# Batched conditional residual matmuls in fp32: coefficients spread and turned on the chip, the opening's products split at the low part, and the order of the opening written anew

## The chip, the cores and the metric

The kernel runs on one core of a Trainium2 chip. The metric is the device time of one execution in microseconds (us). Three runs of the kernel before took 391.84, 392.59 and 393.45 us; the median is 392.59.

## What is computed

```python
# x (8, 256, 1024), coeff (8,), mask (8, 1024, 1024) int32 of ones,
# W (1024, 1024), bias (1024,), weight (8, 1024, 1024), ids (8,), one weight matrix for each batch
sign = 2 * mask - 1
x = x + einsum('bsi,oi->bso', x, W) + bias + einsum('bsi,bio->bso', x, sign) * coeff[:, None, None]
x = x + einsum('bsi,boi->bso', x, weight[ids])
```

The kernel folds the first line into one product for each batch, with the matrix M = transpose(W + 1) + coeff * sign (the added 1 on the diagonal is the residual), and calls its result h. The second line is h times the transpose of (w + 1), where w is the batch's weight matrix.

## The kernel before

**Tiles.** There are B = 8 batches, and K = 8 blocks of 128 input rows in each. A chunk is one block of one batch: a 128x1024 piece of the mask (512 KB), which becomes a 128x1024 piece of M. There are 64 chunks. A unit is 128 output rows of a batch's w (512 KB, fetched by four DMAs), and there are 64 of those too.

**Precision.** TensorE multiplies in fp32r, a rounded form of fp32. So every factor is split into a high part (the rounded value) and a low part (what is left), and each product is made of three matmuls: high by high, high by low, low by high. Transposes are matmuls against the 128x128 identity `ident`.

**The way of a chunk n.** SP fetches the mask (`load_mask`). ScalarE (ACT) turns it into signs (`sign`). VectorE (DVE) adds WT and the scaled signs (`add_sum`, L795), ACT rounds the sum to M_hi (`round_M`, L624), DVE takes the rest M_lo (`rest_M`, L803), and TensorE (PE) does 24 matmuls of 256 columns (`first`, by `product`, L469). WT[k] comes from W's own block: DMA, diagonal added by GpSimd (POOL, L387), eight transposes on PE (`turn_W`, L443), copy by ACT (`copy_WT`, L604).

**The way of a unit g.** DMA (`load_unit`), diagonal by POOL (`add_diagonal`, L372), transposed in place by DVE (`turn_w`, L811), rounded by ACT (`round_w`, L639), rest by DVE or, for the units of `is_pooled`, by POOL (`rest_w`, L180). `second(b, t)` is 24 matmuls of 512 columns (L540). Before `second(b, 0)` and `second(b, 2)` PE waits (`wait_w`) for the low parts of the first and of the last four of batch b's units.

**The way of x and h.** x arrives in halves of a batch, is transposed on PE (`turn_x`, L464) for batches 0 to 2, rounded by ACT (`round_x`, L649), and its rest is taken by DVE (`rest_x`, L820). After a batch's eight chunks ACT and DVE make h_hi and h_lo from the sums with the bias (`round_h`, L663, and `rest_h`, L831).

**The opening.** Batches 0 and 1 are woven into each other: `OPENING` lists their 16 chunks, numbered n = 0 to 15. For batch 1 only four of a chunk's eight output blocks find room among the accumulators at first; the other four come later, from stored parts (`rest(k)`, 12 matmuls), into `turn_ps`. Each engine has its own queue of instructions, written out by hand up to chunk 15 (and a few steps on), and semaphores join them. From chunk 16 (`OPEN`) on, one loop writes the rest. An engine works its queue in order, so a step that waits holds all behind it. SP issues nearly all DMAs in order, and a `load_mask` or `load_unit` that waits for its buffer holds those behind it.

**What the change touches.** `coeffs` holds the eight coefficients on all 128 partitions. They come by one DMA with a broadcast source (L295); `add_sum` needs them. `keep_busy` (L426) is dummy transposes on PE before its first work. In the opening `first(n)` waits for M_lo and x_lo before any of its matmuls:

```python
pe.wait_ge(M_done, n + 1)
products(b, k, M_hi_place(b, k)[0], M_lo_place(b, k)[0]).then_inc(first_done, 1)
```

Only chunks 0, 1 and 3 (`HIGH_FIRST`) do their eight high-by-high matmuls ahead of that wait.

## Time and profile before

| | |
|---|---|
| median of 3 runs | 392.59 us (391.84 to 393.45) |
| the profiled execution | 391.91 us |
| its span in the trace | 390.1 us |
| TensorE busy (matmul) | 380.9 us, 98% |
| VectorE busy | 346.9 us, 89% |
| ScalarE busy | 258.2 us, 66% |
| GpSimd busy | 84.9 us, 22% |
| DMA | 88.59 MB, mean 227 GB/s |

The span is what the trace covers; the time of the execution is 1.8 us longer. Busy shares are of the span. Matmuls are pipelined: a group of 8 counts from its first start to its last end, so two groups overlap by a tenth of a microsecond or two.

### The profile page before, as it was taken

The page shows a single profiled execution, that of the slowest core. Times are in us where ns is not written, and L with a number is a line of the kernel's source. Part 1 is how long each engine was busy: PE and PEld are TensorE (multiplying, and loading weights), DVE is VectorE, ACT ScalarE, POOL GpSimd, SP SyncE. Part 2 cuts the span into 40 slices and gives each one's busy share as a digit, 9 for nine tenths or more (in the row PEclk, how much of TensorE's full clock was granted, in tenths as well). Part 3 has the DMA queues.
Part 4 walks back from the last instruction along what each step waited for, and adds up shares of the span by engine and source line. Part 5 has one row for each costly group of instructions (what it writes and reads, how often), then busy time and mean ns, then how long its engine had stood idle before and what let it go on. Part 6 is the DMA issues. An engine that isn't in the chain of part 4 may idle for free.

```text
span 390.1 us, 7300 instructions
## 1 busy us (share of the span) xinstructions
PE 380.9 (98%) x2455; PEld 347.8 (89%) x2455; DVE 346.9 (89%) x339; ACT 258.2 (66%) x321; POOL 84.9 (22%) x95
## 2 busy tenths in 40 slices
PE   8999999999999999999999999999999999999996
PEld 8989899888899999999999999999999999999885
DVE  0889999889999999999999999999999999998930
ACT  3998797655676765686576767667665785755521
POOL 1111253642022130403004030312004030131000
PEclk9999999999999999999999999999999999999999
DMA  7999976788978999798998889788978789545411
GB/s 246 373 347 303 269 244 182 223 246 243 285 176 233 246 267 251 200 243 238 255 232 218 259 246 250 200 238 249 256 195 255 227 237 254 156 136 164 136 54 54
DMA packets 104408, 88.59 MB, mean 227 GB/s; under 512 B 49586, under 2 KB 90546, under 8 KB 104370
## 3 DMA queue, kind: packets, MB, share of 16 engines
q1 hardware_dynamic: 99618, 79.21, 75.1%
q10 hardware_dynamic: 4752, 8.92, 6.4%
q8 instruction: 19, 0.31, 0.3%
q14 instruction: 19, 0.16, 0.1%
HBM read 79.70 MB, written 8.39 MB: 226 GB/s over the span
## 4 chain that ended last, share of the span: by engine, by line
PE 84%; DVE 6%; DMA 4%; ACT 2%; issue 1%; POOL 1%; SPq 0%; ACTq 0%; POOLq 0%
PE second_ps L540 39%; PE first_ps L469 36%; PE turn_ps L469 3%; PE first_ps L540 3%; DMA natural<-in_mask_Bx4096x_ik_dram 3%; DMA masks<-in_mask_Bx4096x_ik_dram 2%; PE first_ps L426 1%; PE second_ps L469 1%; DVE M_lo L803 1%; DVE masks L795 1%; DVE h_lo L803 1%; DVE natural L795 1%; POOL w_lo_left L180 1%; DVE natural L811 1%; DVE h_lo L820 1%
## 5 line engine op out<-in xcount | busy, mean ns | idle before, releaser
L469 PE MATMUL first_ps<-x_lo,M_hi 128*128 128x256 f32 x416 | 115.5, 283 | 0.8 <-DVE M_lo L803 0.8
L469 PE MATMUL first_ps<-x_hi,M_hi 128*128 128x256 f32 x416 | 115.6, 283 | 0.3 <-ACT M_hi L624 0.3
L469 PE MATMUL first_ps<-x_hi,M_lo 128*128 128x256 f32 x416 | 115.6, 283 | 0.2 <-DVE M_lo L803 0.2
L624 ACT CAST M_hi<-masks 128x1024 fp32r<-128x1024 f32 (+1 forms) x57 | 57.5, 1010 | 67.2 <-DVE masks L795 54.8
L795 DVE SCALAR_TENSOR_TENSOR masks<-masks,coeffs,WT 128x1024 f32<-128x1024 f32 x60 | 77.6, 1295 | 15.3 <-ACT WT L604 9.1
L372 POOL TENSOR_TENSOR natural<-natural,ident 32x128 f32<-32x128 f32 x62 | 37.4, 603 | 200.1 <-DVE masks L795 159.0
L469 PEld LDWEIGHTS first_ps<-x_lo,M_hi 128*128 128x128 f32 x416 | 78.7, 192 | 2.0 <-DVE M_lo L803 1.0
L469 PEld LDWEIGHTS first_ps<-x_hi,M_hi 128*128 128x128 f32 x416 | 78.7, 192 | 1.5 <-ACT M_hi L624 0.5
L469 PEld LDWEIGHTS first_ps<-x_hi,M_lo 128*128 128x128 f32 x416 | 78.7, 192 | 0.5 <-DVE M_lo L803 0.4
L811 DVE STREAM_TRANSPOSE natural<-natural 128x1024 f32<-128x1024 f32 x62 | 76.3, 1235 | 1.2 <-POOL natural L372 1.0
L803 DVE TENSOR_TENSOR M_lo<-masks,M_hi 128x1024 fp32r<-128x1024 f32 (+1 forms) x57 | 68.3, 1198 | 2.6 <-ACT M_hi L624 2.6
L609 ACT ACTIVATE masks<-masks 128x1024 f32<-128x1024 int32 x60 | 62.7, 1055 | 5.7 <-DMA masks<-in_mask_Bx4096x_ik_dram 5.2
L540 PE MATMUL second_ps<-w_hi_right,h_lo 128*128 128x512 f32 x112 | 43.7, 390 | 0.0
L540 PE MATMUL second_ps<-w_hi_left,h_lo 128*128 128x512 f32 x112 | 43.7, 390 | 0.0
L540 PE MATMUL second_ps<-w_hi_left,h_hi 128*128 128x512 f32 x112 | 43.7, 390 | 0.0
L540 PE MATMUL second_ps<-w_hi_right,h_hi 128*128 128x512 f32 x112 | 43.7, 390 | 0.0
L540 PE MATMUL second_ps<-w_lo_left,h_hi 128*128 128x512 f32 x112 | 43.6, 389 | 0.0
L540 PE MATMUL second_ps<-w_lo_right,h_hi 128*128 128x512 f32 x112 | 43.6, 389 | 0.0
L639 ACT CAST w_hi_right<-natural 128x1024 fp32r<-128x1024 f32 x32 | 33.4, 1052 | 10.5 <-PE turn_ps L469 4.2
L639 ACT CAST w_hi_left<-natural 128x1024 fp32r<-128x1024 f32 x30 | 31.5, 1050 | 12.8 <-DVE natural L811 11.6
L180 DVE TENSOR_TENSOR w_lo_right<-natural,w_hi_right 128x1024 fp32r<-128x1024 f32 x24 | 32.3, 1344 | 2.7 <-ACT w_hi_right L639 2.7
L180 DVE TENSOR_TENSOR w_lo_left<-natural,w_hi_left 128x1024 fp32r<-128x1024 f32 x23 | 29.2, 1269 | 0.3 <-ACT w_hi_left L639 0.2
(97 smaller groups left out, 570.6 us busy)
## 6 DMA issues: line engine op xcount, KB each, us to landing
natural<-in_L_cond_weight_dram SPq DMA_DIRECT2D x248, 128.0 KB, 3.4
masks<-in_mask_Bx4096x_ik_dram SPq DMA_DIRECT2D x59, 512.0 KB, 5.0
out_dram<-out_sb ACTq DMA_DIRECT2D x32, 256.0 KB, 3.4
x_nat<-in_x_dram SPq DMA_DIRECT2D x160, 32.0 KB, 3.1
W_nat<-in_L_cond_W_dram SPq DMA_DIRECT2D x8, 512.0 KB, 8.4
x_nat<-in_x_dram SPq DMA_DIRECT2D x4, 512.0 KB, 5.7
natural<-in_mask_Bx4096x_ik_dram SPq DMA_DIRECT2D x4, 512.0 KB, 9.6
natural<-in_x_dram SPq DMA_DIRECT2D x2, 512.0 KB, 7.7
```

The source lines that it names most:

```text
L180: return engine.tensor_tensor(w_part(w_lo, g), turned_unit(g), w_part(w_hi, g).bitcast(F32), ALU.subtract)
L372: nc.gpsimd.tensor_tensor(diag, diag, ones, ALU.add).then_inc(w_diag_added, 1)
L426: nc.tensor.transpose(first_ps[:, 0, :P], ident[:, :], ident[:, :])
L469: return nc.tensor.matmul(acc(b, u), left, right, start=(k == 0 and u % 2 == 0 and j == begins), stop=(k == K - 1 and u % 2 == 1 and j == ...
L540: done = nc.tensor.matmul(out_ps(b, t), left, right, start=(u == 0 and j == 0), stop=(u == K - 1 and j == 2))
L609: nc.scalar.activation(tile.bitcast(F32), tile, ACT.Copy, scale=2.0, bias=-1.0).then_inc(sign_done, 1)
L624: done = nc.scalar.copy(part.rearrange("p u (a j) -> p a u j", j=SQ), whole[:, :, u0:u0 + part.shape[1], :])
L639: nc.scalar.copy(w_part(w_hi, g), turned_unit(g)).then_inc(w_hi_done, 1)
L795: nc.vector.scalar_tensor_tensor(out=tile, in0=tile, scalar=coeffs[:, b:b + 1], in1=WT[:, k, :], op0=ALU.mult, op1=ALU.add).then_inc(sum_d ...
L803: done = nc.vector.tensor_tensor(part.rearrange("p u (a j) -> p a u j", j=SQ), whole[:, :, u0:u0 + part.shape[1], :], rounded.rearrange("p ...
L811: nc.vector.transpose(tile, tile).then_inc(w_turned, 1)
L820: nc.vector.tensor_tensor(x_half(x_lo, h_lo, b, half), source, x_half(x_hi, h_hi, b, half).bitcast(F32), ALU.subtract).then_inc(x_done, 1)
```

## The change

Four things, all before chunk 20:

1. **Coefficients.** The broadcast DMA is gone. A DMA on ACT's queue brings them as a column on 8 partitions (into a spare part of `out_sb`); DVE spreads the column to 8x128, PE transposes that to 128x8, and DVE copies it to `coeffs`. The load of the batch's ids also moves from SP's queue to ACT's, and the bias loads move back on SP's queue to behind unit 0.
2. **Split products.** `first(n)` becomes `high(n)`, 16 matmuls (8 for batch 1) that need M_hi and x but not M_lo, and `low(n)`, the 8 (or 4) that need M_lo. Other work may stand between them.
3. **keep_busy** goes from 20, 11, 6 and 2 transposes to 15, 4, 4, 4 and 4.
4. **Order.** The lists of all five engines are new, and reach to chunk 19; the loop begins at chunk 20 (`LOOP`). `round_h` and `rest_h` are cut into pieces with other steps between them.

```diff
+LOOP = 20
-HIGH_FIRST = (0, 1, 3)
-EARLY_AT = {1: 3, 3: 4, 4: 6, 6: 7, 8: 9}
...
+        coeff_column, coeff_rows = out_sb[:B, 0, :1], out_sb[:B, 1, :P]
...
             load_W(0)
-            sp.dma_start(coeffs[:, :], coeff.rearrange("(a b) -> a b", a=1).to_broadcast([P, B])
-                         ).then_inc(coeffs_loaded, DMA)
             load_x(0, 0)
             load_W(1)
-            load_ids_and_bias()
             load_mask(1)
             load_mask(2)
+            load_W(2)
             load_x(1, 0)
-            load_W(2)
...
+            def high_units(n, units):
+                b, k = chunk_of(n)
+                hi, lo = x_part(x_hi, h_hi, b), x_part(x_lo, h_lo, b)
+                _, M_h = M_hi_place(b, k)[0]
+                for u in units:
+                    product(b, k, u, 0, M_h[:, u, :], hi[:, k, :], 0, 2)
+                if k % 4 == 0:
+                    pe.wait_ge(x_done, half_count(b, k // 4) + 1)
+                for u in units:
+                    product(b, k, u, 1, M_h[:, u, :], lo[:, k, :], 0, 2)
+            def high(n):
+                b, k = chunk_of(n)
+                _, M_h = M_hi_place(b, k)[0]
+                pe.wait_ge(M_hi_done, n + 1)
+                if k % 4 == 0:
+                    pe.wait_ge(x_hi_done, half_count(b, k // 4) + 1)
+                if (b, k) == (1, 0):
+                    pe.wait_ge(x_done, half_count(1, 0) + 1)
...
+            def low(n):
+                b, k = chunk_of(n)
+                hi = x_part(x_hi, h_hi, b)
+                _, M_l = M_lo_place(b, k)[0]
+                pe.wait_ge(M_done, n + 1)
+                for u in range(M_l.shape[1]):
+                    done = product(b, k, u, 2, M_l[:, u, :], hi[:, k, :], 0, 2)
+                done.then_inc(first_done, 1)
...
             pe.wait_ge(ident_steps, 2)
-            keep_busy(20)
+            keep_busy(15)
+            pe.wait_ge(coeffs_spread, 1)
+            nc.tensor.transpose(first_ps[:, 3, :B], coeff_rows, ident[:B, :B]).then_inc(coeffs_turned, 1)
+            keep_busy(4)
             turn_W(0)
-            keep_busy(11)
+            keep_busy(4)
             turn_x(0, 0)
...
+            nc.scalar.dma_start(coeff_column, coeff.rearrange("(b a) -> b a", a=1)).then_inc(coeffs_loaded, DMA)
+            nc.scalar.dma_start(ids_row[:, :], ids.rearrange("(a b) -> a b", a=1)).then_inc(ids_loaded, DMA)
             sign(0)
...
             dve.wait_ge(coeffs_loaded, DMA)
+            nc.vector.tensor_copy(coeff_rows, coeff_column.to_broadcast([B, P])).then_inc(coeffs_spread, 1)
+            dve.wait_ge(coeffs_turned, 1)
+            nc.vector.tensor_copy(coeffs[:, :], first_ps[:, 3, :B]).then_inc(coeffs_ready, 1)
+            dve.wait_ge(coeffs_ready, 1)
             add_sum(0)
...
-            rest_h(0)
+            rest_h(0, 2, 8)
+            add_sum(OPEN)
             turn_w(4)
```

**PE, the very start**, as the kernel before has it (the rows are runs of like instructions; `ident` alone is `keep_busy`, `W_nat` is `turn_W`, `x_nat` and `natural` are `turn_x`):

```order
L426 MATMUL first_ps<-ident 128x128 x20
L443 MATMUL turn_ps<-ident,W_nat 128x128 x8
L426 MATMUL first_ps<-ident 128x128 x11
L464 MATMUL second_ps<-ident,x_nat 128x128 x8
L426 MATMUL first_ps<-ident 128x128 x6
L443 MATMUL turn_ps<-ident,W_nat 128x128 x8
L426 MATMUL first_ps<-ident 128x128 x2
L469 MATMUL first_ps<-x_hi,M_hi 128x256 x8
L469 MATMUL first_ps<-x_hi,M_lo 128x256 x8
L469 MATMUL first_ps<-x_lo,M_hi 128x256 x8
```

and as the change has it:

```order
L484 MATMUL first_ps<-ident 128x128 x15
L618 MATMUL first_ps<-ident,out_sb 128x8
L484 MATMUL first_ps<-ident 128x128 x4
L501 MATMUL turn_ps<-ident,W_nat 128x128 x8
L484 MATMUL first_ps<-ident 128x128 x4
L522 MATMUL second_ps<-ident,x_nat 128x128 x8
L484 MATMUL first_ps<-ident 128x128 x4
L501 MATMUL turn_ps<-ident,W_nat 128x128 x8
L484 MATMUL first_ps<-ident 128x128 x4
L527 MATMUL first_ps<-x_hi,M_hi 128x256 x8
L527 MATMUL first_ps<-x_lo,M_hi 128x256 x8
L527 MATMUL first_ps<-x_hi,M_lo 128x256 x8
```

Behind the opening transposes, the coefficients' own transpose (L618) now stands ahead of `turn_W(0)`, and chunk 0's matmuls with M_lo go last of the three groups.

**DVE, from unit 2's rest to unit 7's rest** (L811 and L933 are `turn_w`, L180 and L184 `rest_w`, L831 and L953 `rest_h`), before:

```order
L180 TENSOR_TENSOR w_lo_left<-natural,w_hi_left 128x8x128
L831 SCALAR_TENSOR_TENSOR h_lo<-first_ps,bias_col,h_hi 128x256 x8
L811 STREAM_TRANSPOSE natural<-natural 128x1024 x3
L180 TENSOR_TENSOR w_lo_right<-natural,w_hi_right 128x8x128
L831 SCALAR_TENSOR_TENSOR h_lo<-second_ps,bias_col,h_hi 128x256 x4
L831 SCALAR_TENSOR_TENSOR h_lo<-turn_ps,bias_col,h_hi 128x256 x4
L811 STREAM_TRANSPOSE natural<-natural 128x1024
L180 TENSOR_TENSOR w_lo_right<-natural,w_hi_right 128x8x128
```

and in the change, from behind chunk 15's rest on:

```order
L953 SCALAR_TENSOR_TENSOR h_lo<-first_ps,bias_col,h_hi 128x256 x6
L917 SCALAR_TENSOR_TENSOR masks<-masks,coeffs,WT 128x1024
L933 STREAM_TRANSPOSE natural<-natural 128x1024 x2
L953 SCALAR_TENSOR_TENSOR h_lo<-second_ps,bias_col,h_hi 128x256 x3
L933 STREAM_TRANSPOSE natural<-natural 128x1024
L953 SCALAR_TENSOR_TENSOR h_lo<-second_ps,bias_col,h_hi 128x256
L953 SCALAR_TENSOR_TENSOR h_lo<-turn_ps,bias_col,h_hi 128x256
L184 TENSOR_TENSOR w_lo_right<-natural,w_hi_right 128x8x128
L933 STREAM_TRANSPOSE natural<-natural 128x1024
L953 SCALAR_TENSOR_TENSOR h_lo<-turn_ps,bias_col,h_hi 128x256 x3
L184 TENSOR_TENSOR w_lo_right<-natural,w_hi_right 128x8x128
```

The sum of chunk 16 (L917) now stands ahead of units 4 to 7, and the transposes of units 6 and 7 are woven into `rest_h(1)`.

## Rows read from the trace of the kernel before

**Rows 1.** Page, span, busy time and granted clock in tenths.
```profile
span 390.1 us, 7300 instructions
PE 380.9 (98%) x2455; PEld 347.8 (89%) x2455; DVE 346.9 (89%) x339; ACT 258.2 (66%) x321; POOL 84.9 (22%) x95
...
PEclk9999999999999999999999999999999999999999
```
**Rows 2.** Chain that ended last, 98 to 124 us: start, duration, what.
```profile
98.48 3.14 PE first_ps L469 x24
...
107.09 5.75 PE first_ps L469 x48
112.84 5.47 PE second_ps L540 x24
118.31 5.75 PE first_ps L469 x48
```
**Rows 3.** Timeline of PE: the start, one later turn, rest(3), second(0, 2).
```profile
1.59 4.53 PE L426 MATMUL first_ps<-ident 128*128 128x128 f32 x20 [1.59 <-POOL ident L381]
...
7.71 1.36 PE L426 MATMUL first_ps<-ident 128*128 128x128 f32 x11
...
12.00 1.21 PE L469 MATMUL first_ps<-x_hi,M_hi 128*128 128x256 f32 x8 [0.30 <-ACT M_hi L624]
...
30.04 1.06 PE L464 MATMUL turn_ps<-ident,x_nat 128*128 128x128 f32 x8 [0.97 <-ACT WT L604]
30.86 0.36 PE L469 MATMUL first_ps<-x_lo,h_hi 128*128 128x256 f32 x1
...
56.62 0.28 PE L469 MATMUL turn_ps<-h_lo,w_hi_right 128*128 128x256 f32 x1
...
82.75 0.48 PE L540 MATMUL first_ps<-w_hi_right,h_lo 128*128 128x512 f32 x1
```
**Rows 4.** Waits of PE between 12 and 99 us: total, times, longest.
```profile
PE first_ps L469 <- DVE M_lo L803: 1.1, 2, 0.8
PE turn_ps L464 <- ACT WT L604: 1.0, 1, 1.0
PE turn_ps L443 <- DMA W_nat<-in_L_cond_W_dram: 0.7, 1, 0.7
PE turn_ps L469 <- ACT WT L604: 0.7, 1, 0.7
```
**Rows 5.** DMA queues, 5 to 6 us: the packets of that microsecond.
```profile
DMA packets 310, 0.11 MB, mean 112 GB/s; under 512 B 124, under 2 KB 301, under 8 KB 310
```
**Rows 6.** Windows: us, busy of PE, PEld, DVE, ACT, POOL; clock, DMA share, GB/s.
```profile
6.00:16.00 10.00, 9.47 (x74) 9.03 (x73) 5.79 (x6) 6.62 (x7) 1.53 (x3) 1.00 1.09 362
...
9.07:82.54 73.47, 69.93 (x535) 66.23 (x533) 67.21 (x74) 58.39 (x78) 22.73 (x20) 1.00 0.92 276
9.07:49.86 40.79, 37.25 (x305) 35.49 (x303) 37.05 (x36) 34.07 (x40) 7.85 (x10) 1.00 1.10 323
...
200.00:250.00 50.00, 50.00 (x322) 45.71 (x321) 47.70 (x47) 34.62 (x42) 9.80 (x11) 1.00 0.88 231
```
**Rows 7.** Timeline of DVE: the first sum, two steps beside POOL, unit 7's rest, chunk 20's.
```profile
9.07 1.29 DVE L795 SCALAR_TENSOR_TENSOR masks<-masks,coeffs,WT 128x1024 f32<-128x1024 f32 x1 [9.07 <-ACT WT L604]
...
53.70 3.48 DVE L795 SCALAR_TENSOR_TENSOR masks<-masks,coeffs,WT 128x1024 f32<-128x1024 f32 x2
...
73.33 2.66 DVE L180 TENSOR_TENSOR w_lo_right<-natural,w_hi_right 128x1024 fp32r<-128x1024 f32 x1 [0.89 <-ACT w_hi_right L639]
...
81.40 1.23 DVE L180 TENSOR_TENSOR w_lo_right<-natural,w_hi_right 128x1024 fp32r<-128x1024 f32 x1 [1.12 <-ACT w_hi_right L639]
...
111.37 1.23 DVE L803 TENSOR_TENSOR M_lo<-masks,M_hi 128x1024 fp32r<-128x1024 f32 x1
```
**Rows 8.** Timeline of POOL: the two rests beside which DVE's steps are long.
```profile
51.57 3.33 POOL L180 TENSOR_TENSOR w_lo_left<-x_nat,w_hi_left 128x1024 fp32r<-128x1024 f32 x1
...
72.50 2.41 POOL L180 TENSOR_TENSOR w_lo_right<-natural,w_hi_right 128x1024 fp32r<-128x1024 f32 x1 [1.33 <-ACT w_hi_right L639]
```

384 lines of the change are left out of this document (248 added, 136 removed).

## The prediction

> **What bounds the kernel now.** I read the page first: PE is busy for 380.9 of 390.1 us [rows 1], so whatever moves the end must move PE. The chain that ended last shows where PE has room. From 98.48 us on it is PE alone, piece after piece: two chunks in 5.75 us, a `second` in 5.47 us, nothing between them, and chunk 20 begins at 118.31 us [rows 2]. The loop behind that is not changed. So the questions are how much earlier chunk 20 can begin, and whether the loop can then keep up.
>
> PE's own work from chunk 0's first matmul at 12.00 us to 118.31 us is 20 chunks at 5.75 / 2 = 2.88 us, or 57.5; six `second` at 5.47, or 32.8; and 11 turns (W2 to W7, x10, x01, x11 and batch 2's halves) at 30.86 - 30.04 = 0.82, or 9.0 [rows 2, 3]. That is 99.3 us in 106.3: PE loses 7.0 us there. Its largest waits name 1.1 + 1.0 + 0.7 + 0.7 = 3.5 of them [rows 4]; the rest is smaller waits, the handing over after each, and under 0.1 us after each turn, which stays. About 6.1 us can be had at most. One wait, 0.8 us for chunk 17's M_lo, ends at 98.48 us [rows 2, 4]; the others lie before 50 us and are for ACT's copies of WT, a W block, and M_lo, so they come from the order and from the DMA, which moves 362 GB/s there with all its engines busy [rows 6].
>
> **The head.** The DMA has one hole, the microsecond from 5 us on, at 112 GB/s, with 124 packets of under 512 bytes, the coefficients' above all [rows 5]. Against 362 GB/s that is (362 - 112) x 1 us, 250 KB, or 0.7 us lost. The change takes the coefficients and the ids from SP's queue and puts the bias far back on it, so x's first half and all behind it lands about 0.7 us earlier. The first sum, though, starts at 9.07 us because it waits for the copy of WT[0] [rows 7]. That follows from W0's landing, and W0 is ahead of the coefficients in the queue: it stays. What moves is `turn_x(0, 0)`: it comes behind 4 dummies in place of 11 (7 x 1.36 / 11, under 0.9 us [rows 3]), and its x is there earlier. So `round_M(0)` starts at the first sum's end, 9.07 + 1.29, and is no longer behind `round_x`; a cast later chunk 0 begins, at about 11.4: **0.6 us gained**. The new steps (small DMAs on ACT's queue, two tiny DVE copies, one transpose) have no row. Below they cost nothing, being over before 9.07 us; a gain of their own is excluded, since `coeffs` was not what the first sum waited for. Above, if the column lands late, PE idles up to 0.5 us and `turn_W(0)` slips by as much. I take 0: 15 dummies last to 1.59 + 15 x 4.53 / 20 = 5.0 us anyway [rows 3].
>
> **The opening, to 50 us.** `high` lets PE do two thirds of a chunk while DVE still makes M_lo. The count of matmuls stays at 24 a chunk. I walked the five queues: 1.2 us a sum or transpose on DVE, under that a rest [rows 7], about a microsecond an ACT step, and each transfer landing when its bytes are through at 350 GB/s (a little under the 362 of [rows 6]) with a lag of 1 to 2 us. PE then waits for under a microsecond at W3 and for less at M_hi or x_lo of chunks 2 and 5, and reaches the end of `low(11)` at about 51 us. The same work is done at 56.62 us now, where `rest(3)` begins [rows 3]. By PE alone that is 5.6 us. ACT is the tight engine: 34.07 us of work in 40.79 [rows 6], and in the walk it is never idle from 10 to 43 us.
>
> **Where DVE takes some of it back.** `second(0, 2)` waits for the low parts of units 4 to 7. Now unit 7's rest runs from 81.40 us, DVE's next step starts at 82.54, and `second(0, 2)` at 82.75 [rows 3, 7]: PE and DVE arrive together. With the change PE would be there at about 77; DVE is not. It works 67.21 of the 73.47 us from its first sum to that point, so it idles 6.26 [rows 6]. Its list to that point holds the same steps and one more, the sum of chunk 16, 1.2 us. Five of its waits stay in my walk (for WT[1] 0.65, for the signs of masks 3 and 4 0.3 each, of masks 6 and 12 0.4 each), with hand-overs 2.3 us. So unit 7 is done at 82.54 - (6.26 - 2.3) + 1.2 = 79.8 us, and `second(0, 2)` starts at 80.0: **2.75 us gained, not 5.6.** The head's 0.6 is inside this.
>
> Two of DVE's steps before that point are stretched by POOL's rests beside them: two sums last 3.48 us where 2.4 is usual, a rest 2.66 where 1.2 is [rows 7, 8], 2.6 us in all. The change moves these neighbours about, and four pooled rests fall there; I keep the 2.6. With no stretch unit 7 comes 2.6 us sooner, with four 2.6 us later. The Trainium skill (GPSIMD Engine Reference, section 1. Specifications) says that GpSimd shares its SBUF interfaces with VectorE and contends with instructions that have two SBUF inputs. The trace agrees, with the rows just named. By it transposes, and the pieces of `rest_h` whose sum is in PSUM, are good neighbours, and the new order has more of them there: the sum would lie nearer its fast end, 385.6.
>
> **From there to chunk 20.** The 0.8 us wait before 98.48 us (1.0 with its hand-over) goes: `high(17)` needs no M_lo, and `turn_x(2, 1)` and both `high` stand before the two `low`. **1.0 us gained.** PE waits nowhere else in the walk; M_lo of chunks 16 to 19 comes 3 us or more ahead. Chunk 20 starts at 118.31 - 2.75 - 1.0 = 114.6 us.
>
> **The loop.** Chunk 20's M_lo is ready at 111.37 + 1.2 = 112.6 us now, 5.7 us ahead of its use [rows 2, 7]. In the change its cast waits for `low(18)`, which ends a `low(19)` and a `second` (1.0 + 5.47 us) before chunk 20; a cast and a rest later it is 4.3 us ahead. DVE works 47.70 of 50 us in the loop [rows 6], so it can hardly catch up, but its steps follow PE there. I cost this at nothing; the cover is 4.3 us.
>
> **Sum.** 391.91 - 2.75 - 1.0 = **388.2 us**, against the profiled execution's own time. The median of the runs shown is 0.7 higher, which the range takes in.
>
> **Rivals.**
> - *PE is never held (20 in 100).* Fewer stretched steps on DVE and fewer waits bring unit 7 to 77 us. Then PE's 6.1 and the head's 0.6 are all gained: 391.91 - 6.7 = 385.2. For it: DVE's idle time is many small waits that an order can remove. Against it: almost all of it would have to vanish.
> - *ACT and the DMA hold the opening (15).* The DMA moves the same bytes before 50 us, at full rate already, and ACT's masks come when they come. Late by a microsecond at two or three W blocks, PE gains only the head's 0.6, the 1.0 before chunk 17 and some 0.8 between: 389.5.
> - *The loop gives it back (12).* With less lead PE waits for M_lo or h_lo at the head of each batch, 0.5 us in each of six: 388.2 + 3 = 391.2, no difference.
> - *Slower: PE's clock (8).* The 20 dummies at the start take 0.226 us each, the 11 at 7.7 us take 0.12 [rows 3]: PE works at half pace first, though the row of the granted clock is full throughout [rows 1]. Now 39 dummies stand in an almost unbroken row; the change has 31, and stops for the coefficients. If the pace then stays half, 0.24 us a matmul of 256 columns, for the first 40 matmuls and five turns, it costs 4.8 + 4.1 us, of which waits cover 1.5: 388.2 + 7.4 = 395.6. It decides the sign from 3.75 us of such loss on. Against it: 0.97 us of idleness before 30.04 us leaves a turn at 0.1 us a transpose [rows 3]. The Trainium skill (TensorE: Matmul & The Clock Gate, Part 1) says that the throttled state is the default and activity releases it; by that alone fewer dummies and a pause speak against this change.
>
> **How the numbers follow.** Forecast 45, rivals 20, 15, 12 and 8. That the change does not do what it says is no case: the new order of steps is there on each engine. A measurement of this kernel can tell about 0.5%, 2.0 us. Faster by more: 45 + 20 + two thirds of the 15, 75. Within: the other third and the 12, 17. Slower: 8. The range goes down to 385.2, PE's floor, and up to 391.2: that takes in the forecast with all four stretches (390.8), 389.5 with the median's 0.7, and the loop's case. It leaves out the clock and the edges of the others.
>
> **What would show it.** Chunk 0's first matmul at 11.4 us. No hole in the DMA from 5 us on. The end of `low(11)`, chunk 12's high products next, at 51 us. PE waiting 1.5 to 3 us for unit 7's rest before `second(0, 2)` at 80 us; if it does not, the first rival holds. No wait before chunk 17. Chunk 20 at 114.6 us, and no wait in the loop. Transposes of 0.2 us after 8 us would show the last rival. The forecast is wrong if chunk 20 begins before 112 or after 117 us.

## The result, and the profile after

The kernel after takes 389.58 us (median of 5 runs, 388.57 to 391.49); beside it on the same chip the kernel before takes 392.04 (5 runs, 391.53 to 393.45). The ratio is 0.9942 with a 95% interval of 0.9926 to 0.9957: faster by 0.6%, some 2.5 us. The median is 1.4 us above the 388.2 forecast, and the profiled execution, 389.8 us, 1.6 above it. Medians below are over all runs of a kernel; the ratios leave disturbed runs out.

From the page of the kernel after, the lines that answer to [rows 1]:

```profile
span 388.0 us, 7293 instructions
...
PE 380.8 (98%) x2448; PEld 348.1 (90%) x2448; DVE 343.0 (88%) x341; ACT 257.3 (66%) x321; POOL 85.9 (22%) x95
...
PEclk9999999999999999999999999999999999999999
```

PE's busy time is what it was (380.9 before). The span is 2.1 us shorter, so what went is idle time of PE. All waits of PE in the kernel after, to set beside [rows 4] (in total, times, longest):

```profile
PE first_ps L484 <- POOL ident L395: 1.6, 1, 1.6
PE second_ps L611 <- issue: 0.8, 1, 0.8
PE turn_ps L522 <- DMA x_nat<-in_x_dram: 0.4, 1, 0.4
PE first_ps L618 <- DVE out_sb L962: 0.4, 1, 0.4
PE first_ps L527 <- DVE h_lo L925: 0.4, 1, 0.4
PE first_ps L527 <- ACT M_hi L724: 0.3, 1, 0.3
```

The four waits of [rows 4], 3.5 us, are gone, and so is a fifth that those rows leave out, 0.6 us of `turn_W` for DVE (L820). Small ones stand in other places. The lines of the code moved: L484 is `keep_busy`, L618 the transpose of the coefficients, L501 `turn_W`, L522 `turn_x`, L527 a product of a chunk, L611 one of `second`. Chain of waits after, from 93 us on (start, duration, what), beside [rows 2]:

```profile
93.64 1.09 PE turn_ps L522 x8
94.74 3.84 PE first_ps L527 x32
98.57 0.75 issue
99.33 5.72 PE second_ps L611 x24
...
116.27 5.75 PE first_ps L527 x48
```

Chunk 20 begins at 116.27 us, 2.04 us before the 118.31 of the kernel before. That is the whole gain of the span: behind it, in this execution, the loop neither adds nor loses. But there is a new piece, 0.75 us of waiting ahead of a `second`. The timeline of PE over the same places as [rows 3]:

```profile
5.48 0.27 PE L618 MATMUL first_ps<-ident,out_sb 8*128 8x8 f32 x1 [0.43 <-DVE out_sb L962]
...
6.59 1.92 PE L501 MATMUL turn_ps<-ident,W_nat 128*128 128x128 f32 x8
...
9.15 1.66 PE L522 MATMUL second_ps<-ident,x_nat 128*128 128x128 f32 x8
...
12.85 1.22 PE L527 MATMUL first_ps<-x_hi,M_hi 128*128 128x256 f32 x8 [0.30 <-ACT M_hi L724]
...
53.15 0.52 PE L527 MATMUL second_ps<-h_hi,M_hi 128*128 128x256 f32 x3
...
57.05 0.62 PE L527 MATMUL first_ps<-x_hi,h_lo 128*128 128x256 f32 x3 [0.38 <-DVE h_lo L925]
...
80.16 0.47 PE L611 MATMUL first_ps<-w_hi_right,h_lo 128*128 128x512 f32 x1
...
93.64 0.55 PE L522 MATMUL turn_ps<-ident,x_nat 128*128 128x128 f32 x3 [0.43 <-DMA x_nat<-in_x_dram]
```

Four things are to be seen. PE pauses 0.43 us for the coefficients, and its transposes take 0.2 us and more until the x turn at 9.15 us, in which the pace doubles (eight in 1.66 us): chunk 0 begins at 12.85 us, later than the 12.00 of before. Still, `low(11)` is over at 53.15 us, against 56.62. From chunk 0 to there PE took 40.3 us in place of 44.6; this is where the gain comes from. Third, `second(0, 2)` begins at 80.16 us (82.75 before): 0.9 of the 3.5 us is lost on the way, 0.38 of it in the wait for chunk 13's M_lo at 57.05. Fourth, of the 2.6 us that are left there, 0.55 is given back by chunk 20.

The timeline of DVE (L962 spreads the coefficients, L917 is `add_sum`, L959 turns the bias, L933 transposes a unit, L184 a unit's rest):

```profile
5.21 0.21 DVE L962 COPY out_sb<-out_sb 8x128 f32<-8x128 f32 x1 [5.21 <-DMA out_sb<-in_condB_coeff_dram]
...
9.70 1.38 DVE L917 SCALAR_TENSOR_TENSOR masks<-masks,coeffs,WT 128x1024 f32<-128x1024 f32 x1 [3.74 <-ACT WT L704]
...
47.23 0.21 DVE L959 STREAM_TRANSPOSE bias_col<-bias_rows 128x32 f32<-128x32 f32 x1 [1.84 <-DMA bias_rows<-in_L_cond_b_dram]
...
78.64 1.23 DVE L184 TENSOR_TENSOR w_lo_right<-natural,w_hi_right 128x1024 fp32r<-128x1024 f32 x1
...
89.95 1.25 DVE L933 STREAM_TRANSPOSE natural<-natural 128x1024 f32<-128x1024 f32 x1 [3.45 <-POOL natural L386]
...
96.88 2.35 DVE L184 TENSOR_TENSOR w_lo_left<-natural,w_hi_left 128x1024 fp32r<-128x1024 f32 x2
```

Unit 7's rest ends at 78.64 + 1.23 = 79.87 us. The wait at 99.33 us, which PE's rows put down to "issue", is read here: the last of its inputs to come is unit 11's rest, the second of the two at 96.88, which ends at 99.23. DVE had idled for 3.45 us before 89.95, waiting for unit 10, and from there worked off a queue without a gap.

Where the loads of these units stand is told by SP's timeline (L276 is `load_unit`, L258 `load_x`) and by POOL's rest of unit 4:

```profile
75.48 5.08 SPq L276 DMA_DIRECT2D natural<-in_L_cond_weight_dram  x8
...
87.39 0.40 SPq L258 DMA_DIRECT2D x_nat<-in_x_dram  x1
```
```profile
72.28 2.42 POOL L184 TENSOR_TENSOR w_lo_right<-natural,w_hi_right 128x1024 fp32r<-128x1024 f32 x1 [1.44 <-ACT w_hi_right L739]
```

In the kernel before, the second half of batch 2's x left SP ahead of unit 8:

```profile
71.65 0.40 SPq L254 DMA_DIRECT2D x_nat<-in_x_dram  x1
```

Windows (us; busy of PE, PEld, DVE, ACT, POOL; clock, DMA share, GB/s), beside [rows 5, 6]:

```profile
5.00:6.00 1.00, 0.57 (x4) 0.50 (x4) 0.38 (x2) 0.59 (x1) 0.00 (x0) 1.00 1.14 346
...
9.70:79.85 70.15, 69.33 (x532) 66.30 (x531) 65.13 (x74) 58.26 (x79) 21.74 (x19) 1.00 0.86 275
```

The hole in the DMA is filled: 346 GB/s where there were 112.

### The profile page after: what moved, and what is told of

Its sections match the earlier page's. It is cut to its first block, busy times and chain, and to the rows that moved or that the text cites. A ratio compares the mean times of both kernels' runs of the same rounds, so it can differ in the third digit from the quotient of the medians.

```text
span 388.0 us, 7293 instructions
## 1 busy us (share of the span) xinstructions
PE 380.8 (98%) x2448; PEld 348.1 (90%) x2448; DVE 343.0 (88%) x341; ACT 257.3 (66%) x321; POOL 85.9 (22%) x95
## 4 chain that ended last, share of the span: by engine, by line
PE 76%; ACT 7%; DVE 5%; SPq 3%; DMA 3%; issue 2%; POOL 2%; ACTq 0%; POOLq 0%; DVEq 0%
PE second_ps L611 39%; PE first_ps L527 35%; DVE masks L917 2%; SPq L276 2%; DMA x_nat<-in_x_dram 2%; ACT masks L709 1%; ACT M_hi L724 1%; DMA out_sb<-in_condB_coeff_dram 1%; DVE M_lo L925 1%; SPq L273 1%; POOL w_lo_left L184 1%; ACT h_hi L763 1%; ACT WT L704 1%; DMA bias_rows<-in_L_cond_b_dram 1%; DVE w_lo_right L925 1%
## 5 line engine op out<-in xcount | busy, mean ns | idle before, releaser
L527 PE MATMUL first_ps<-x_hi,M_hi 128*128 128x256 f32 x416 | 109.4, 284 | 0.3 <-ACT M_hi L724 0.3
L527 PE MATMUL first_ps<-x_lo,M_hi 128*128 128x256 f32 x416 | 109.0, 283 | 0.0
L527 PE MATMUL first_ps<-x_hi,M_lo 128*128 128x256 f32 x416 | 108.5, 284 | 0.0
L917 DVE SCALAR_TENSOR_TENSOR masks<-masks,coeffs,WT 128x1024 f32<-128x1024 f32 x60 | 76.8, 1282 | 9.9 <-ACT masks L709 5.6
L386 POOL TENSOR_TENSOR natural<-natural,ident 32x128 f32<-32x128 f32 x62 | 39.0, 629 | 198.7 <-DMA natural<-in_L_cond_weight_dram 108.7
L933 DVE STREAM_TRANSPOSE natural<-natural 128x1024 f32<-128x1024 f32 x62 | 76.3, 1234 | 6.0 <-POOL natural L386 6.0
L527 PEld LDWEIGHTS first_ps<-x_hi,M_hi 128*128 128x128 f32 x416 | 76.1, 192 | 1.6 <-ACT M_hi L724 0.5
L527 PEld LDWEIGHTS first_ps<-x_lo,M_hi 128*128 128x128 f32 x416 | 76.0, 192 | 0.9
L527 PEld LDWEIGHTS first_ps<-x_hi,M_lo 128*128 128x128 f32 x416 | 75.7, 192 | 0.0
L925 DVE TENSOR_TENSOR M_lo<-masks,M_hi 128x1024 fp32r<-128x1024 f32 (+1 forms) x57 | 68.4, 1199 | 0.6 <-ACT M_hi L724 0.6
L611 PE MATMUL second_ps<-w_hi_left,h_lo 128*128 128x512 f32 x112 | 43.9, 392 | 0.8 <-issue 0.8
L611 PE MATMUL second_ps<-w_hi_right,h_lo 128*128 128x512 f32 x112 | 43.8, 391 | 0.0
L611 PE MATMUL second_ps<-w_hi_right,h_hi 128*128 128x512 f32 x112 | 43.8, 391 | 0.0
L611 PE MATMUL second_ps<-w_hi_left,h_hi 128*128 128x512 f32 x112 | 43.8, 391 | 0.0
L611 PE MATMUL second_ps<-w_lo_left,h_hi 128*128 128x512 f32 x112 | 43.7, 390 | 0.0
L611 PE MATMUL second_ps<-w_lo_right,h_hi 128*128 128x512 f32 x112 | 43.6, 390 | 0.0
L184 DVE TENSOR_TENSOR w_lo_right<-natural,w_hi_right 128x1024 fp32r<-128x1024 f32 x24 | 30.7, 1281 | 0.7 <-ACT w_hi_right L739 0.7
L184 DVE TENSOR_TENSOR w_lo_left<-natural,w_hi_left 128x1024 fp32r<-128x1024 f32 x23 | 28.2, 1231 | 0.2 <-ACT w_hi_left L739 0.2
```

The source lines that it names most:

```text
L184: return engine.tensor_tensor(w_part(w_lo, g), turned_unit(g), w_part(w_hi, g).bitcast(F32), ALU.subtract)
L386: nc.gpsimd.tensor_tensor(diag, diag, ones, ALU.add).then_inc(w_diag_added, 1)
L527: return nc.tensor.matmul(acc(b, u), left, right, start=(k == 0 and u % 2 == 0 and j == begins), stop=(k == K - 1 and u % 2 == 1 and j == ...
L611: done = nc.tensor.matmul(out_ps(b, t), left, right, start=(u == 0 and j == 0), stop=(u == K - 1 and j == 2))
L917: nc.vector.scalar_tensor_tensor(out=tile, in0=tile, scalar=coeffs[:, b:b + 1], in1=WT[:, k, :], op0=ALU.mult, op1=ALU.add).then_inc(sum_d ...
L925: done = nc.vector.tensor_tensor(part.rearrange("p u (a j) -> p a u j", j=SQ), whole[:, :, u0:u0 + part.shape[1], :], rounded.rearrange("p ...
```

## The experiments

Eleven edits, and the changed kernel once more. The first question was the head, where chunk 0 came later and not earlier; the second, what stands between PE and an earlier chunk 20.

**The old head under the new order.** The changed kernel with the broadcast DMA and the dummies of before:

```diff
             load_W(0)
+            sp.dma_start(coeffs[:, :], coeff.rearrange("(a b) -> a b", a=1).to_broadcast([P, B])
+                         ).then_inc(coeffs_loaded, DMA)
             load_x(0, 0)
...
-            keep_busy(15)
-            pe.wait_ge(coeffs_spread, 1)
-            nc.tensor.transpose(first_ps[:, 3, :B], coeff_rows, ident[:B, :B]).then_inc(coeffs_turned, 1)
-            keep_busy(4)
+            keep_busy(20)
             turn_W(0)
-            keep_busy(4)
+            keep_busy(11)
             turn_x(0, 0)
...
```

> The changed kernel with the old head: coefficients by the broadcast DMA on SP's queue, and 20, 11, 6 and 2 dummy transposes; ids, bias and all orders as changed. Theory 1 (the new head costs time: its pause and its fewer dummies leave PE at half pace for longer): chunk 0's first matmul at 11.9 to 12.1 us in place of 12.85, and chunk 20 about as much earlier, at 115.4 in place of 116.27; span 387.1 in place of 388.0. Rival (the later waits, for x of batch 2 and for unit 11, set chunk 20 whatever the head does): chunk 0 at 12.0, but chunk 20 within 0.2 us of 116.27, span 387.8 to 388.1.

Measured: 389.81 us (6 runs, 388.69 to 391.15), ratio 0.9940 (0.9917 to 0.9962), span 387.9. Chunk 0 begins at 11.38 us, 1.47 earlier than in the profile after, and the span is 0.1 us shorter. Two of its rows tell where the rest stayed, the timeline of PE at 57 and 94 us:

```profile
56.95 0.62 PE L525 MATMUL first_ps<-x_hi,h_lo 128*128 128x256 f32 x3 [0.80 <-DVE h_lo L919]
```
```profile
94.21 1.09 PE L520 MATMUL turn_ps<-ident,x_nat 128*128 128x128 f32 x8 [0.87 <-DMA x_nat<-in_x_dram]
```

By 52.58 us, where `low(11)` is over, all but 0.57 of the 1.47 us is gone (53.15 after). The wait for chunk 13's M_lo, which ended at 57.05 us, ends at 56.95, only longer; `second(0, 2)` is at 80.28 us (80.16 after). What limits PE at 57 us is DVE, and DVE is limited there by the bias, not by the head: it waits 2.58 us for the load, until 47.39 us (1.84 us, until 47.23, in the kernel after). This kernel also has the hole in the DMA again, 105 GB/s from 5 to 6 us, though its ids and bias are loaded as in the change: the hole comes with the broadcast.

**The new head under the old order.** The kernel before with the coefficients' column, their transpose, and the dummies of the change (no other change; the ids and the bias stay):

```diff
             load_W(0)
-            sp.dma_start(coeffs[:, :], coeff.rearrange("(a b) -> a b", a=1).to_broadcast([P, B])
-                         ).then_inc(coeffs_loaded, DMA)
             load_x(0, 0)
...
-            keep_busy(20)
+            keep_busy(15)
+            pe.wait_ge(coeffs_spread, 1)
+            nc.tensor.transpose(first_ps[:, 3, :B], coeff_rows, ident[:B, :B]).then_inc(coeffs_turned, 1)
+            keep_busy(4)
             turn_W(0)
...
```

> The kernel before with the new head alone: coefficients as a column by ACT's queue, spread and turned on the chip, 15, 4, 4, 4 and 4 dummies; ids and bias stay on SP's queue where they were. Theory 1: chunk 0 at 12.8 us in place of 12.00 and span 390.9 in place of 390.1, slower by 0.2%. Rival (the 0.7 us of DMA won back makes the opening's masks and W blocks come earlier, and its waits for them shrink): span 390.1 or less.

Measured: 391.85 us (12 runs, 391.15 to 394.35), ratio 0.9997 (0.9983 to 1.0012), span 390.1. Chunk 0 begins at 10.80 us, and nothing comes of it. Its timeline of PE at the head:

```profile
5.48 0.23 PE L549 MATMUL first_ps<-ident,out_sb 8*128 8x8 f32 x1 [0.42 <-DVE out_sb L842]
...
6.13 1.04 PE L445 MATMUL turn_ps<-ident,W_nat 128*128 128x128 f32 x8
...
10.80 1.21 PE L471 MATMUL first_ps<-x_hi,M_hi 128*128 128x256 f32 x8
```

The same pause, 0.42 us, and the same dummies; yet the turn of W takes 1.04 us here and 1.92 in the profile after. So the pause as such does not hold the pace down. Under the old order the new head is worth nothing to the end, and under the new order the old head costs nothing.

**The split alone.** The kernel before, where in the opening all 16 chunks do the products with M_hi first and those with M_lo last, both at the chunk's old place:

```diff
-HIGH_FIRST = (0, 1, 3)
+HIGH_FIRST = tuple(range(16))
...
                 for u in range(M_h.shape[1]):
                     product(b, k, u, 0, M_h[:, u, :], hi[:, k, :], 0, 2)
+                if k % 4 == 0:
+                    pe.wait_ge(x_done, half_count(b, k // 4) + 1)
+                for u in range(M_h.shape[1]):
+                    product(b, k, u, 1, M_h[:, u, :], lo[:, k, :], 0, 2)
                 pe.wait_ge(M_done, n + 1)
                 for u in range(M_h.shape[1]):
-                    product(b, k, u, 1, M_l[:, u, :], hi[:, k, :], 0, 2)
...
+                    done = product(b, k, u, 2, M_l[:, u, :], hi[:, k, :], 0, 2)
```

> The kernel before with all 16 opening chunks doing their products with M_hi first and those with M_lo last, at the same places in PE's order, all else as before. Theory (the split lets PE start a chunk one DVE rest earlier wherever PE waits for M_lo): only 0.2 to 0.4 us of PE's waits between 12 and 50 us are for M_lo, so span 389.7 to 390.1. Rival (the split is where most of the 4.3 us won before 53 us come from): span 388 or less.

Measured: 392.13 us (12 runs, 391.52 to 392.69), ratio 1.000 (0.999 to 1.001), span 390.6. Without other work between the two parts, the wait for M_lo only turns up elsewhere: PE waits 1.5 us for a W block and 1.1 for x in this profile.

**The new order without the split.** The changed kernel, with a chunk's 24 matmuls together at the place of its `low`, behind the wait for M_lo. (`rest`, the turns and the other four queues keep their places.)

```diff
-            high(0)
-            low(0)
+            first(0)
             turn_W(2)
             turn_x(1, 0)
-            high(1)
             turn_W(3)
-            low(1)
-            high(2)
-            high(3)
+            first(1)
             turn_W(4)
-            high(4)
-            low(2)
-            low(3)
+            first(2)
+            first(3)
...
```

> The changed kernel with each of the 16 opening chunks' matmuls together again, at the place of its low part, waiting for M_lo and x_lo first; high and low stay split for chunks 16 to 19, and all orders of the other engines stay. Theory (the split fills PE's waits only together with the new order: PE needs something to do while DVE makes M_lo): PE waits for M_lo in the first 50 us, 2 to 4 us in all; what follows is bound by DVE's lateness, so chunk 20 at 116.5 to 118.5, span 388.3 to 390.3. Rival (the order alone gave the gain): waits before 50 us within 0.5 us of the changed kernel's and span 388.0.

Measured: 393.66 us (12 runs, 391.93 to 395.97), ratio 1.0047 (1.0026 to 1.0067): slower than the kernel before. PE's waits in it:

```profile
PE turn_ps L501 <- ACT WT L688: 1.7, 2, 1.0
...
PE first_ps L527 <- DVE M_lo L909: 1.4, 1, 1.4
...
PE turn_ps L501 <- DVE x_lo L926: 1.0, 1, 1.0
```

With the products whole, PE stops for WT, M_lo and x_lo at places where it has high products to do in the change. The profiled execution was the fastest of the twelve, 391.93 us, and no longer than the kernel before; where the others lost up to 4 us more is not shown. The split without the order is worth 0, the order without the split costs 0.5%, both together gain 0.6%. The two belong together.

**No pause for the coefficients.** In the changed kernel their transpose moves to behind `turn_W(0)`, and the row of dummies is not broken:

```diff
-            keep_busy(15)
+            keep_busy(19)
+            turn_W(0)
             pe.wait_ge(coeffs_spread, 1)
             nc.tensor.transpose(first_ps[:, 3, :B], coeff_rows, ident[:B, :B]).then_inc(coeffs_turned, 1)
             keep_busy(4)
-            turn_W(0)
-            keep_busy(4)
```

> The changed kernel with 19 dummies in a row, then turn_W(0), and the coefficients' transpose behind it; the dummies after it stay 4, 4 and 4. Theory 1 with the pause as the cause: turn_W(0) at 6.0 to 6.2 us in place of 6.59, the change to full pace at its end as in the kernel before, chunk 0 at 11.5 to 11.9 us, span 386.7 to 387.1. Rival (fewer dummies after turn_W(0) are the cause): full pace comes inside turn_x(0, 0) at 10 us again, chunk 0 at 12.3 or later, span 387.5 or more.

Measured: 390.90 us (12 runs, 388.00 to 394.69), ratio 0.9949 (0.9929 to 0.9969), span 389.9. The head is faster, chunk 0 at 11.05 us; the time is not. Here a second thing showed. Timelines of DVE (the low part of chunk 15 is its L924), of POOL (L184, the rest of unit 3) and of PE, and then the windows behind them (in each line PE's busy time is the number behind the length, and the last three numbers are the clock, the DMA's share and its GB/s):

```profile
64.44 0.68 DVE L924 TENSOR_TENSOR M_lo<-masks,M_hi 128x512 fp32r<-128x512 f32 x1
65.04 2.83 DVE L924 TENSOR_TENSOR w_lo_right<-masks,w_hi_right 128x512 fp32r<-128x512 f32 x1
```
```profile
64.81 2.52 POOL L184 TENSOR_TENSOR w_lo_left<-natural,w_hi_left 128x1024 fp32r<-128x1024 f32 x1 [1.38 <-ACT w_hi_left L738]
```
```profile
67.92 1.15 PE L527 MATMUL second_ps<-h_hi,M_lo 128*128 128x256 f32 x4 [2.20 <-DVE w_lo_right L924]
```
```profile
66.00:68.00 2.00, 0.07 (x1) 0.08 (x1) 2.00 (x2) 0.00 (x0) 1.92 (x2) 1.00 0.67 201
68.00:70.00 2.00, 2.00 (x10) 2.00 (x11) 2.00 (x6) 0.00 (x0) 1.02 (x3) 0.51 0.47 142
70.00:72.00 2.00, 2.00 (x11) 1.91 (x11) 2.00 (x3) 0.30 (x1) 0.07 (x1) 0.64 0.69 202
72.00:74.00 2.00, 2.00 (x11) 1.64 (x10) 2.00 (x4) 2.00 (x5) 0.00 (x0) 1.00 0.88 275
```

The second half of chunk 15's rest takes 2.83 us in place of 0.68, because it began 0.23 us after POOL's rest; it ends 0.54 us after POOL does. PE stands still for 2.20 us, and then the granted clock is 0.51 for two microseconds and 0.64 for the next two. In the kernel after the two steps stand just as close, the other way round (timelines of DVE and of POOL):

```profile
65.23 0.68 DVE L925 TENSOR_TENSOR w_lo_right<-masks,w_hi_right 128x512 fp32r<-128x512 f32 x1
```
```profile
65.23 2.93 POOL L184 TENSOR_TENSOR w_lo_left<-natural,w_hi_left 128x1024 fp32r<-128x1024 f32 x1 [1.88 <-ACT w_hi_left L739]
```

There DVE's step keeps its 0.68 us and POOL's takes 2.93 where 2.4 is usual. In this profile both begin at 65.23 us, in those of the old head and of the second run below DVE is 0.01 and 0.02 ahead: which is first hangs on a few hundredths of a microsecond.

**The bias turned later.** The changed kernel; DVE turns the bias behind `turn_w(1)`, so that it no longer stops for the load:

```diff
             add_sum(12)
-            turn_bias()
             rest_M(10)
...
             turn_w(1)
+            turn_bias()
             add_sum(14)
```

> The changed kernel with DVE's transposing of the bias moved in DVE's order from behind the sum of chunk 12 to behind the transpose of unit 1, some 5 us later. Theory 2 (DVE's 1.8 to 2.6 us wait for the late bias DMA makes DVE late; that lateness runs through ACT and POOL into the loads of units 8 to 11 and comes out as PE's waits at 57, 93 and 99 us): no wait for the bias, M_lo of chunk 13 about 1.8 us earlier, no PE wait at 57 us and less than half of the 1.2 us at 93 and 99 us, chunk 20 at 114.8 to 115.4 us, span 386.5 to 387.1. Rival (DVE has the slack for it, since it next waits for units and signs): DVE loses the same time at its next waits and chunk 20 stays within 0.4 us of 116.27.

Measured: 391.92 us (12 runs, 389.06 to 397.69), ratio 0.9971 (0.9950 to 0.9991). The expected span was missed by far: the profiled execution, one of the two longest, took 397.01 us. The waits for the bias and for chunk 13 are gone from it, but two collisions are in it. Timelines of DVE (the rest of unit 2) and of POOL (the rest of unit 1):

```profile
63.35 2.36 DVE L184 TENSOR_TENSOR w_lo_left<-natural,w_hi_left 128x1024 fp32r<-128x1024 f32 x1
```
```profile
62.22 2.40 POOL L184 TENSOR_TENSOR w_lo_left<-x_nat,w_hi_left 128x1024 fp32r<-128x1024 f32 x1
```

In the kernel after, POOL is through with unit 1 at 63.35 us and DVE's rest of unit 2, from 63.53 us on, takes 1.18 us. Here unit 3 came later (POOL adds its diagonal at 61.69 us, 59.51 after), and POOL's rest of unit 1 with it; DVE is held for 1.2 us more. That brings it to the second collision: chunk 15's first half takes 2.84 us from 65.63 us on, beside POOL's rest of unit 3 from 65.08 us, PE waits 3.2 us for it, and the clock is down to 0.50 in the window from 70 to 72 us. Three waits for M_lo in the loop, 3.0 us in all, come on top. In 6 of the 12 runs the mean granted clock was 0.996 or less. The first collision goes with the late bias: in the four profiles that have it unit 2's rest takes 2.17 to 2.37 us, in the six with the bias at its place 1.18 to 1.44. That the other runs lost their time in the same way is not shown.

**POOL's diagonals first.** The changed kernel; POOL adds the diagonals of units 4 and 5 ahead of its rest of unit 3:

```diff
             pool.wait_ge(w_pooled, 1)
-            rest_w(3)
-            pool.wait_ge(w_pooled, 2)
             add_diagonal(4)
...
             pool.wait_ge(w_diag_added, 6)
+            rest_w(3)
+            pool.wait_ge(w_pooled, 2)
             add_diagonal(6)
```

> The changed kernel with POOL's diagonals of units 4 and 5 moved ahead of its rest of unit 3. Theory 2: these diagonals now wait some 9 us behind that rest, and DVE waits 0.4 us for them; done earlier, they bring units 4 and 5 at most 0.4 us earlier; chunk 20 at 115.9 to 116.3, span 387.6 to 388.0. Rival (POOL's order, not the bias, sets the loads of units 8 to 11): span below 387.2.

Measured: 390.03 us (12 runs, 388.73 to 392.51), ratio 0.9949 (0.9931 to 0.9967), span 388.1. No gain in the time, though the stage moved: unit 4 is transposed at 69.36 us (69.81 after), unit 8's load leaves SP at 75.02 (75.48), and the `second` that waits for unit 11 starts at 98.95 (99.33).

**Both of these.**

```diff
-            turn_bias()
             rest_M(10)
...
             turn_w(1)
+            turn_bias()
...
             pool.wait_ge(w_pooled, 1)
-            rest_w(3)
-            pool.wait_ge(w_pooled, 2)
             add_diagonal(4)
...
+            rest_w(3)
+            pool.wait_ge(w_pooled, 2)
             add_diagonal(6)
```

> Both edits: the bias transposed later on DVE, and POOL's diagonals of units 4 and 5 ahead of its rest of unit 3. Theory 2: with DVE earlier, POOL's rest of unit 3 is earlier too and the diagonals behind it matter little: as e5_bias_late within 0.5 us, span 386.2 to 387.0. Rival: POOL holds DVE as soon as the bias does not, so the pair gives over 0.7 us more than the bias alone.

Measured: 390.03 us (6 runs, 388.64 to 391.60), ratio 0.9943 (0.9922 to 0.9963), span 387.8. PE now waits 0.7 us before `second(0, 0)` for POOL's rest and 0.5 before the `second` at 99 us. The span is above the 386.2 to 387.0 expected. POOL's rest of unit 3 now starts at 66.55 us, behind chunk 15's rest, and no run has a low clock.

**The changed kernel once more**, unedited, beside the next three, to see its own spread.

> The changed kernel once more, unedited, for the spread of its times beside the edits. Theory 3 (in some executions POOL's rest of unit 3 starts just ahead of DVE's rest of chunk 15 and stretches it to 2.8 us; PE then waits 2 to 3 us and its clock drops): times spread over more than 2.5 us, with some over 391, where the kernel before keeps within 2. Rival (the spread is the chip's, of all kernels alike): its spread is that of the kernel before.

Measured: 390.22 us (12 runs, 388.14 to 398.83), ratio 0.9949 (0.9927 to 0.9970), span 388.6. Ten of the runs lie between 388.14 and 391.12; the others took 393.50 and 398.83, with granted clocks of 0.996 and 0.987. The 29 runs of the kernel before in the same session lie between 391.35 and 393.79. From its timeline of PE, the head and two chunks of the loop:

```profile
6.12 1.05 PE L501 MATMUL turn_ps<-ident,W_nat 128*128 128x128 f32 x8
...
11.03 1.21 PE L527 MATMUL first_ps<-x_hi,M_hi 128*128 128x256 f32 x8
...
98.52 0.47 PE L611 MATMUL second_ps<-w_hi_left,h_lo 128*128 128x512 f32 x1 [0.16 <-issue]
...
163.49 0.39 PE L527 MATMUL first_ps<-x_lo,M_hi 128*128 128x256 f32 x1 [0.29 <-DVE M_lo L925]
...
209.19 0.39 PE L527 MATMUL first_ps<-x_lo,M_hi 128*128 128x256 f32 x1 [0.57 <-DVE M_lo L925]
```

The very same kernel has chunk 0 at 11.03 us here and at 12.85 in the profile after: the moment of full pace differs from execution to execution. The `second` that is at 99.33 us there is at 98.52 here, 0.81 us earlier, and yet the span is 0.6 longer. Two waits for M_lo in the loop, at 163 and 209 us, take 0.29 and 0.57 us of these 1.4.

**A guard.** The changed kernel; POOL starts its rest of unit 3 only when all 16 chunks of the opening have their low parts. The two steps can then not meet:

```diff
             pool.wait_ge(w_pooled, 1)
+            pool.wait_ge(M_done, OPEN)
             rest_w(3)
```

> The changed kernel with one wait more: POOL starts its rest of unit 3 only when DVE has done the rest of chunk 15. Theory 3: the collision cannot happen, DVE's two halves of chunk 15's rest take 0.7 to 0.95 us each in any profile, no time is over 391 us, and the spread is under 2 us; the median is 389.0 to 389.8. Rival (the spread has another cause): spread as of the changed kernel, some times over 391.

Measured: 390.01 us (6 runs, 388.86 to 391.51), ratio 0.9941 (0.9923 to 0.9959), span 389.7. No run has a low clock, and the halves of chunk 15's rest take 0.68 us each, as expected. The rest of the expectation was missed: two of the six times are over 391 us and the spread is 2.65 us; the median stays. Its profile has a wait of 1.07 us for chunk 13 and waits for M_lo in the loop at 119.80 (0.88 us) and 143.01 us (0.52).

**Guard and late bias**, with POOL's diagonal of unit 4 ahead of the guard:

```diff
             pool.wait_ge(w_pooled, 1)
-            rest_w(3)
-            pool.wait_ge(w_pooled, 2)
             add_diagonal(4)
             pool.wait_ge(w_diag_added, 5)
+            pool.wait_ge(M_done, OPEN)
+            rest_w(3)
+            pool.wait_ge(w_pooled, 2)
...
-            turn_bias()
             rest_M(10)
...
             turn_w(1)
+            turn_bias()
```

> The bias transposed later on DVE, and on POOL the diagonal of unit 4 and the wait for chunk 15's rest ahead of the rest of unit 3. Theory 3: e5_bias_late was slower only by the collision; without it the bias edit gives what it was expected to: no PE wait over 0.5 us before 95 us, span 387.2 to 387.6, median 388.9 to 389.5, no time over 391. Rival (the bias wait costs nothing): span 388.0, median as of e10_guard_only.

Measured: 389.23 us (12 runs, 387.42 to 393.79), ratio 0.9926 (0.9907 to 0.9944), span 387.6. This is the lowest median of all; its interval overlaps with that of the unedited change, so a gain over it is not shown. Over the late bias without the guard it is: that ratio was 0.9971 (0.9950 to 0.9991), and the two intervals do not touch. The expected span was met, "no time over 391" was not (391.96 and 393.79). The wait before the `second` at 99 us is 1.10 us in it: `second(0, 2)` is earlier, at 79.60 us, and more of the lead is lost later.

**The same with DVE's queue changed at 85 us**, to shorten that wait: unit 10's transpose, for which DVE idled, goes behind three steps that are ready.

```diff
             rest_x(2, 0)
-            turn_w(10)
             rest_M(OPEN)
...
             rest_w(9)
+            turn_w(10)
             turn_w(11)
```

> As e11_bias_guard, and on DVE the transpose of unit 10 moved behind the rest of chunk 16, the sum of chunk 18 and the rest of unit 9, which now queue behind it while it waits 3.45 us for the unit. Theory 4 (PE's last wait, 0.75 us before second(1, 0), is for DVE's rest of unit 11, late through that queueing): the wait at 99 us goes, chunk 20 at 115.0 to 115.6 us, span 386.7 to 387.3, median 0.3 to 0.7 below e11_bias_guard. Rival (unit 11 itself comes late from SP's queue): the wait stays above 0.4 us.

Measured: 390.16 us (12 runs, 388.27 to 392.22), ratio 0.9945 (0.9925 to 0.9966), span 388.9. The wait before the `second` at 99 us is gone from the profile, as expected, and chunk 20 begins about 1.2 us earlier than in the profile after, the earliest of all. The time does not follow: the loop waits 0.51 us for M_lo at 118.45 us and 1.00 at 187.06. There is also a wait of 1.05 us at 66 us for chunk 15's rest, in spite of the guard: POOL's rest of unit 1 (61.24 us, 2.41 long) stretches DVE's rest of unit 2 (62.37 us) to 2.37 us, which the guard does not prevent. Taking one wait away is not enough; the next in the row takes its share.

## Why the prediction was right in size, and which steps were not

**The size.** The time is 1.4 us over the point and inside the range, and faster. The gain is smaller than said: 3.7 us were forecast, and between the profiled executions it is 2.1, between the medians 2.5. Most of the forecast held: the gain lies between chunk 0 and 50 us and comes from the split with the new order, the end of the DMA's hole is seen, no wait for M_lo stands before chunk 17, and the gain at `second(0, 2)` is 2.59 us of 2.75 said.

**The head: 0.6 us gained, said the forecast; in the profile after 0.85 was lost.** The upper bound, "if the column lands late, PE idles up to 0.5 us", is what took place: the column was issued at 1.21 us and there at 5.21, PE idled 0.43. More was lost by the pace, which is full only from about 10 us on. But the same kernel has chunk 0 at 11.03 us in its other profile, earlier than the 11.4 forecast. So the step failed in another way than one profile suggests: its sign depends on the execution. The first sum did not "stay" at 9.07 us either; it began at 9.70 in the one profile and at 8.36 in the other, behind the copy of WT[0] and so behind the pace of `turn_W(0)`. And little of it reaches the end: between the two profiles 0.8 of 1.8 us is left at the `second` of 99 us, and nothing in the span. Heads that put chunk 0 at 11.38 (old head, changed kernel) and 10.80 us (new head, old order) left the time where it was. That is also the answer on the rival of PE's clock. Transposes of 0.2 us after 8 us did appear, its mark; but full pace came at about 10 us, before chunk 0, and not 40 matmuls later.

**`low(11)` at 51 us: it was 53.15.** In this profile 1.45 of the 2.1 us is the head's, and 0.7 lies between chunk 0 and `low(11)`, where PE is busy for 40.16 of 40.30 us. But an earlier head would have brought only part of the 1.45: with the old head, 1.47 us earlier, `low(11)` was over 0.57 earlier, and in the second profile 0.71 earlier for 1.82; the rest goes into waits behind chunk 0. Behind `low(11)` the step left out the bias. I costed its move at nothing. In the trace it is far back on SP's queue, issued at 43.54 us, and DVE, with `turn_bias` ahead of the rests, waits 1.84 us for it; PE in its turn waits for chunk 13's M_lo at 57.05 us. In the four profiles with the late bias that wait is absent.

**Unit 7's rest at 79.8 us: it was 79.87, by two misses that cancel.** The forecast had DVE busy for 68.4 us and idle for 2.3 from its first sum on. It was busy for 65.13 and idle for 5.02, and began 0.63 us later. The 2.6 us of stretched steps did not come back (no two-input step of DVE before 80 us is longer than 1.5 us), and the wait for the bias took most of what they left. PE did not wait for DVE there, as was said it would by 1.5 to 3 us: it was late itself, and both arrived together, as before the change. By the forecast's own sign this absence would have meant the first rival, 385.2; it did not.

**From 80 us to chunk 20: 1.0 us gained, said the forecast; 0.55 was lost.** This is the term that was mis-sized. From `second(0, 2)` to chunk 20 it took 35.56 us before and 36.11 after. The wait before chunk 17 went, as said, worth 1.0. Against it stand 0.43 us for the x of batch 2 and 0.75 for unit 11's rest, with 0.25 of slower first matmuls (5.72 for 5.47) and a hand-over. "PE waits nowhere else in the walk" was wrong because the walk let the loads come earlier with everything else, and two things kept them back. The load of unit 8 waits for its buffer, which is free when POOL's rest of unit 4 is over: at 74.70 us, 74.91 before [rows 8]. SP issues the load at 75.48 (75.71 before), and in all fourteen profiles, of both kernels and of every edit, it leaves 0.78 to 0.80 us after that rest. POOL's rest did not move with PE, and units 8 to 11 follow it. For x it is the change's own order: it puts the load of the second half of batch 2's x behind units 8 to 11, so that it is issued at 87.39 us in place of 71.65. It takes 6.2 us, and PE, whose turn of it before stood at 88.29 us without a wait, waits until 93.64. Whether this load could have stayed ahead was not tried.

**The loop: no cost, which held in that profile and not in general.** In the profile after, PE waits nowhere behind chunk 20, and M_lo of chunk 20 is ready 4.0 us ahead (4.3 said). In the second profile of the same kernel it waits 0.29 and 0.57 us for M_lo there, with the guard alone 0.88 and 0.52, and in the last kernel, which is earliest at chunk 20, 0.51 and 1.00. In the profile before there is none. So the rival "the loop gives it back" is in part true, in some executions; the cover of 4.3 us is not what every execution has.

**What the forecast did not have at all** is the near-collision at 65 us. Its stretches were costed as an average of 2.6 us, spread over DVE. A stretch is not like that: it is what is left of GpSimd's step when VectorE's would start, nothing or up to 2.2 us, and in front of chunk 15's rest it stopped PE for 2 to 3 us, with the clock down after it. Six kernels have POOL's order of the change there. Five of them (47 runs) have 12 runs with a granted clock of 0.996 or less; the sixth, with the products whole (12 runs), has none, and in its profile POOL's rest of unit 3 begins 0.4 us after the second half of chunk 15's. The five in which POOL's rest of unit 3 is put later (48 runs) have one, and so have the 12 runs of the new head under the old order, where the two steps do not stand together. That speaks for it as the cause of most of the clock's dips; in two profiles it is seen, for the other runs it is not shown.

**Open.** Runs at full clock spread too, up to 393.79 us with guard and late bias and 394.69 without the pause, and none of these was a profiled one. Why the loop waits for M_lo in some profiles and not in others, which cost the last kernel what it had won, is not settled either.

## What to carry to other kernels

When a wait is taken away from the engine that bounds, list the transfers that its next stages need, and ask of each what frees its buffer, whether that engine moves too, and whether the new order has put the transfer back; a lead stays only as far as they do. Splitting work into a part that is ready and a part that is not is worth nothing at the old place, and a late order of the producer is a loss without the split: cost them as one. Look for two-input steps of VectorE and GpSimd that start within a few tenths of a microsecond of each other ahead of a wait of TensorE, and put a semaphore between them. Here the median with the guard alone did not show it; but the 30 runs with a guard have one low clock, and on top of the late bias the guard, with a diagonal moved ahead of it, was worth 0.4%.
